# Fused attention kernel: other orders in the first turn, at the change of layers and inside each turn

## The edit

The first turn projects queries and keys first and values among them, and handles rotary groups two by two; the masks are made between them. At the change of layers, the exchange of the first group is issued ahead of the wait for, and the load of, the output projection's weights. The two steps of the token shift leave the attention of the turn before and go into the feed-forward of the turn before that. In the feed-forward the second matmul of squared norms goes behind the first linear product, and the second gate and linear product swap places. In the attention ScalarE's first copy of turned probabilities goes ahead of the fifth softmax unit instead of behind it.

```diff
@@ -1218,7 +1218,7 @@
 
         shift_ready = signal("shift_ready", 3)
         made = sem("wn_made")
-        EDGES, MASKS, COLUMNS, SPREAD = 5, 8, 10, 11
+        EDGES, COLUMNS, SPREAD, MASKS = 5, 7, 8, 11
         q_col_negated = sem("wn_q_col_negated")
         carried = signal("carried", 2)
         v_done = signal("v_done", SUB)
@@ -1276,6 +1276,10 @@
         def now(eng, signal, turn, k=None):
             eng.wait_ge(signal.sem, signal.at(turn, k))
 
+        def is_first(turn):
+
+            return isinstance(turn, int) and turn == 0
+
         def is_key(j):
 
             return j // 2 % 2
@@ -1335,9 +1339,9 @@
                     load(rope[32 * r:32 * r + 32, :, :],
                          a["rope"][r % 2, :, :, bass.ds(chunk * CHUNK, CHUNK)].rearrange("f r t -> r f t"), rope_in.sem)
 
-            def exchange_halves(turn):
-
-                for g in range(GROUPS):
+            def exchange_halves(turn, first=0, end=GROUPS):
+
+                for g in range(first, end):
                     now(sp, raw_ready, turn, 2 * g + 2)
                     sp.sem_inc(sp_turn, 1)
 
@@ -1358,9 +1362,9 @@
             sp.sem_inc(wo_in.sem, wo_in.credit)
             load(qk_cols[:, :], a["layer_cols"][0, :, 0:2], wqkv_in.sem)
             load_rope(0, 0)
+            load(pairs[:, :, :], a["pairs"], consts_in)
             load(mask_loaded[:, :], a["mask"], consts_in)
             load(starts[:, :, :], a["starts"], consts_in)
-            load(pairs[:, :, :], a["pairs"], consts_in)
             load(mean_of[:, :], a["mean"], consts_in)
             load(ff_cols[:, :], a["layer_cols"][0, :, 2:20], ffn_in.sem)
             exchange_halves(0)
@@ -1378,9 +1382,10 @@
             load(qk_cols[:, :], a["layer_cols"][1, :, 0:2], wqkv_in.sem)
             rope_free(CHUNKS)
             load_rope(CHUNKS, 0)
+            exchange_halves(CHUNKS, 0, 1)
             sp.wait_ge(wo_done.sem, wo_done.at(CHUNKS - 1))
             load_parts(to_wo, to_w1, wo_in.sem)
-            exchange_halves(CHUNKS)
+            exchange_halves(CHUNKS, 1)
             sp.wait_ge(x_out.sem, x_out.at(CHUNKS - 1))
             load_parts(to_w1, LAYER_WEIGHTS, ffn_in.sem)
             load(ff_cols[:, :], a["layer_cols"][1, :, 2:20], ffn_in.sem)
@@ -1410,7 +1415,10 @@
 
             def values(n, w):
 
-                if w == 0:
+                if is_first(n):
+                    now(pe, raw_ready, n, w + 1)
+                    now(pe, raw2_ready, n, w + 1)
+                elif w == 0:
                     now(pe, shift_ready, n)
                 for kt in range(KT):
                     last = product_of_parts(nc, ps[:, 2 + w, :], shifted_x(kt, w),
@@ -1420,7 +1428,12 @@
 
             def project(n, j):
 
-                if j < 4:
+                if is_first(n):
+                    if j == 0:
+                        now(pe, shift_ready, n)
+                    elif j >= 4:
+                        now(pe, v_ready, n, j - 3)
+                elif j < 4:
                     now(pe, v_ready, n, j + 1)
                 else:
                     now(pe, raw_ready, n, j - 3)
@@ -1552,22 +1565,19 @@
                 for j in range(FFT - 1):
                     if j >= 2:
                         now(pe, ge_ready, n, j - 1)
-                    elif next_made is not None:
-                        if j == 0:
-                            now(pe, raw_ready, next_made, 5)
-                            now(pe, raw2_ready, next_made, 5)
-                        else:
-                            now(pe, rk_ready, next_made, 3)
-                    for bank, first, done in ((2 + j % 2, FF, g_done), (4 + j % 2, 0, a_done)):
-                        if j < 2 and bank >= 4 and next_made is not None:
-                            if j == 0:
-                                sum_squares(next_made, 1)
-                            now(pe, raw_ready, next_made, 7 + j)
-                            now(pe, raw2_ready, next_made, 7 + j)
+                    gate, linear = (2 + j % 2, FF, g_done), (4 + j % 2, 0, a_done)
+                    for bank, first, done in (linear, gate) if j == 1 else (gate, linear):
+                        if j < 2 and next_made is not None:
+                            if j == 1 and bank < 4:
+                                now(pe, rk_ready, next_made, 3)
+                            now(pe, raw_ready, next_made, bank + 3)
+                            now(pe, raw2_ready, next_made, bank + 3)
                         if j >= 2 and bank >= 4:
                             now(pe, hidden_ready, n, j - 1)
                         at = first + j * P
                         up_product(bank, lambda r, kt: w1[:, r, kt, at:at + P], first=(at == FF)).then_inc(done.sem, 1)
+                    if j == 0 and next_made is not None:
+                        sum_squares(next_made, 1)
                     if j == 1 and next_made is not None:
                         spread_norms(next_made, 1)
                 now(pe, hidden_ready, n, FFT - 2)
@@ -1627,19 +1637,20 @@
                     spread_norms(n + 1, 0)
                 feed_forward(n, ffn_in.at(layer, 0), n + 1 if more else None)
 
-            for w in range(SUB):
-                values(0, w)
-            pe.wait_ge(consts_in, 16 * N_CONSTS)
             for j in range(4):
                 project(0, j)
+            values(0, 0)
+            values(0, 1)
+            pe.wait_ge(consts_in, 16 * N_CONSTS)
             sum_squares(0, 0)
+            values(0, 2)
+            values(0, 3)
+            pe.wait_ge(made, SPREAD)
+            spread_norms(0, 0)
             for j in range(4, 2 * PAIRS):
                 project(0, j)
-            pe.wait_ge(made, SPREAD)
-            spread_norms(0, 0)
             sum_squares(0, 1)
             spread_norms(0, 1)
-            now(pe, unit_ready, 0)
             for d in range(EARLY // 2):
                 first_scores(0, d)
             with pe.Fori(0, CHUNKS - 1) as n:
@@ -1714,14 +1725,17 @@
                     v.scalar_tensor_tensor(kT[:, first:first + 2, recent], ps[:, rk_banks(g), :], INV_NORM_MAX,
                                            with_cos[:, slots(g), :], ALU.min, ALU.mult).then_inc(unit_ready.sem, 1)
 
-            def queries_and_keys(n):
-                for g in range(GROUPS):
-                    with_cosines(n, g)
-                    with_sines(n, g)
-                    rotate(n, g)
-                    scale_unit(n, g)
-
-            def queries_and_keys_and_feed_forward(n):
+            def queries_and_keys(n, masks):
+                for pair in ((0, 1), (2, 3)):
+                    for step in (with_cosines, with_sines, rotate):
+                        for g in pair:
+                            step(n, g)
+                    if pair == (0, 1):
+                        masks()
+                    for g in pair:
+                        scale_unit(n, g)
+
+            def queries_and_keys_and_feed_forward(n, ahead):
 
                 sum_squares(n)
                 with_cosines(n + 1, 1)
@@ -1734,9 +1748,13 @@
                 scale_unit(n + 1, 0)
                 scale_unit(n + 1, 1)
                 with_cosines(n + 1, 2)
+                if ahead is not None:
+                    shift_high(*ahead)
                 hidden_tile(n, 0)
                 with_sines(n + 1, 2)
                 with_cosines(n + 1, 3)
+                if ahead is not None:
+                    shift_low(*ahead[0:2])
                 hidden_tile(n, 1)
                 rotate(n + 1, 2)
                 hidden_tile(n, 2)
@@ -1865,11 +1883,11 @@
                                            ff_cols[:, 16 + ot:17 + ot], mid[:, ot, 1:CHUNK + 1],
                                            ALU.add, ALU.add).then_inc(x_out.sem, 1)
 
-            def transform(n, chunk, layer, more=True):
+            def transform(n, chunk, layer, ahead=None, more=True):
                 middle(n, chunk, more)
                 dve.wait_ge(ffn_in.sem, ffn_in.at(layer, 0))
                 if more:
-                    queries_and_keys_and_feed_forward(n)
+                    queries_and_keys_and_feed_forward(n, ahead)
                 else:
                     sum_squares(n)
                     scale_centred(n)
@@ -1889,29 +1907,32 @@
             shift_high(0, 0, 0)
             shift_low(0, 0)
             dve.wait_ge(filled, 3)
-            dve.wait_ge(consts_in, 16 * N_CONSTS)
-            v.tensor_scalar(mask[:, :], mask_loaded[:, :], -1.0, None, ALU.mult).then_inc(made, 1)
-            v.tensor_scalar(mask_first[:, WINDOW:2 * WINDOW], mask_loaded[:, WINDOW:2 * WINDOW], -1.0, None, ALU.mult)\
-                .then_inc(made, 1)
-            v.memset(mask_first[:, 0:WINDOW], -MASKED).then_inc(made, 1)
             v.tensor_reduce(spread_cols[:, 0:1], m["ident"][:, 0:P:32], AX, ALU.add).then_inc(made, 1)
             v.tensor_reduce(spread_cols[:, 1:2], m["ident"][:, 16:P:32], AX, ALU.add).then_inc(made, 1)
             dve.wait_ge(made, COLUMNS)
```

(44 more changed lines are left out.)

## What the kernel has to compute

```python
def _layer(x, wqkv, qs, ksc, wo, lg, lb, w1, b1, w2, b2):
    h = shift_token(x)                      # second half of the channels comes from the token before
    q, k, v = jnp.split(h @ wqkv, 3, axis=-1)
    ...
    q = l2norm(q) * qs
    k = l2norm(k) * ksc
    q, k = rotary_xpos(q, k)                # x*cos*scale + rotate_half(x)*sin*scale
    o = local_attention(q, k, v)            # masked softmax over this window and the one before
    x = x + o @ wo
    h = shift_token(x)
    h = (h - mu) / jnp.sqrt(var + 1e-05) * lg + lb
    a, g = jnp.split(h @ w1 + b1, 2, axis=-1)
    x = x + (a * jax.nn.gelu(g, approximate=False)) @ w2 + b2
```

## Baseline

| | us |
|---|---|
| measured, median of 3 | 1842.94 (1842.74 to 1843.44) |
| the profiled execution, its own time | 1844.27 |
| span of its profile | 1842.5 |
| TensorE matmul busy | 1642.9 (89%) |
| VectorE busy | 1272.8 (69%) |
| ScalarE busy | 1111.0 (60%) |
| GpSimd busy | 589.2 (32%) |

### Profiler output for the unedited kernel

One profiled execution on the slowest core, in us unless ns is written; L12 is line 12 of the kernel. 1 busy time (PEld: TensorE's weight loads), 2 busy tenths in 40 slices (PEclk: granted clock), 3 DMA queues, 4 the chain that ended last, 5 costly groups with the idle time before them and its releaser, 6 DMA issues. The chain is left out here.

```text
span 1842.5 us, 35022 instructions
## 1 busy us (share of the span) xinstructions
PE 1642.9 (89%) x11012; PEld 884.5 (48%) x11128; DVE 1272.8 (69%) x2814; ACT 1111.0 (60%) x2406; POOL 589.2 (32%) x791
## 2 busy tenths in 40 slices
PE   3569999959999999999998999999999999788996
PEld 2534444415455454454553535445454454434665
DVE  7744544346868768677694876867769678439986
ACT  4824343436676667666675756766667666537773
POOL 0437575603325133142340513315134142410000
PEclk9889999979999999999999999999999999899998
DMA  3741313141221202213132221221312213410100
GB/s 100 201 133 52 104 52 98 47 103 36 58 46 23 63 17 57 46 23 68 23 81 58 76 58 23 57 46 23 68 23 46 46 27 80 81 35 23 61 32 35
DMA packets 77302, 107.13 MB, mean 58 GB/s; under 512 B 10856, under 2 KB 52920, under 8 KB 76984
## 3 DMA queue, kind: packets, MB, share of 16 engines
q1 hardware_dynamic: 75064, 102.16, 21.9%
q0 software_dynamic: 2176, 4.19, 1.3%
HBM read 57.70 MB, written 14.90 MB: 39 GB/s over the span
## 5 line engine op out<-in xcount | busy, mean ns | idle before, releaser
L2090 POOL TENSOR_SCALAR norm_work<-norm_work,inv_sums 128x256 f32<-128x256 f32 x512 | 259.0, 519 | 229.6 <-DVE inv_sums L1770 228.8
L1980 ACT ACTIVATE norm_work<-masked,neg_top 128x256 f32<-128x256 f32 x512 | 255.1, 499 | 91.0 <-DVE neg_top L1762 81.0
L2098 POOL TENSOR_TENSOR wide<-hidden,wide 128x512 bf16<-128x512 f32 x80 | 108.4, 1355 | 568.0 <-ACT wide L2024 568.0
L1762 DVE CUSTOM_DVE_ANT_0 masked<-banks,mask 128x256 f32<-128x256 f32 x496 | 188.2, 419 | 20.8 <-PE banks L1465 12.8
L1483 PE MATMUL banks<-ident,norm_work 128*128 128x128 f32 x1024 | 154.4, 283 | 26.3 <-POOL norm_work L2090 16.9
L100 PE MATMUL banks<-oT,layer_parts 128*128 128x512 bf16 x448 | 170.6, 381 | 0.8
L99 PE MATMUL banks<-oT,layer_parts 128*128 128x512 bf16 x432 | 164.7, 381 | 4.3 <-issue 2.3
L98 PE MATMUL banks<-oT,layer_parts 128*128 128x512 bf16 x432 | 165.0, 382 | 3.9 <-DVE oT L1835 3.9
L1483 PEld LDWEIGHTS banks<-ident,norm_work 128*128 128x128 f32 x1024 | 111.0, 141 | 77.1 <-POOL norm_work L2090 30.4
L1499 PE MATMUL banks<-wide,V 128*64 128x128 f32 x2048 | 140.5, 279 | 0.0
L1690 DVE TENSOR_TENSOR with_cos<-raw,rope 128x1024 f32<-128x1024 f32 x64 | 92.6, 1446 | 56.1 <-ACT raw L1946 56.1
(11 more groups left out here) (332 smaller groups left out, 3563.3 us busy)
## 6 DMA issues: line engine op xcount, KB each, us to landing
halves_swapped<-raw SPq DMA_DIRECT2D x256, 128.0 KB, 2.3
rope<-in_rope SPq DMA_DIRECT2D x64, 256.0 KB, 4.8
late<-in_weights SPq DMA_DIRECT2D x16, 523.0 KB, 5.2
next_layer<-late SPq DMA_DIRECT2D x16, 261.5 KB, 3.9
tk_x<-in_x SPq DMA_DIRECT2D x8, 512.0 KB, 4.2
layer_parts<-lags SPq DMA_DIRECT2D x8, 512.0 KB, 7.8
gate_branch<-ACC SPq DMA_DIRECT2D x8, 512.0 KB, 3.1
end_loads<-in_x SPq DMA_DIRECT2D x8, 512.0 KB, 3.9
```

Source lines behind the costliest of these rows:

```text
L1762: v.tensor_tensor_reduce(masked(u, e), ps[:, bank, at:at + 2 * WINDOW], mask_first[:, :] if first and w == 0 else mask[:, :], 1.0, -MASKED ...
L1980: f(probs[:, u % (DEEP + 1), e, :], masked(u, e), ACT.Exp, scale=-1.0, bias=neg_top[:, u % DEEP, e:e + 1], accum_out=sums[:, w, h:h + 1]). ...
L2090: g.tensor_scalar(probs[:, u % (DEEP + 1), e, :], probs[:, u % (DEEP + 1), e, :], inv_sums[:, w, 2 * p + e:2 * p + e + 1], 1.0, ALU.mult, ...
L2098: g.tensor_tensor(hh[:, LO, j, :], hidden[:, j % 2, :], hh[:, HI, j, :], ALU.subtract)\
```

## On the chip

The kernel needs nearly the same time, 0.36% less.

| | before | after |
|---|---|---|
| measured, median, us | 1843.70 | 1837.43 |
| the profiled execution, its own time | 1844.27 | 1837.32 |
| span of its profile | 1842.5 | 1835.5 |
| TensorE matmul busy | 1642.9 (89%) | 1646.5 (90%) |
| VectorE busy | 1272.8 (69%) | 1271.0 (69%) |

The ratio of after to before is 0.9964, 95% interval 0.9957 to 0.9972: 6 to 7 us less, where 20 were forecast. (The median of before is of the runs taken beside those of after; alone it was 1842.94.)

A forecast was written before the change was run, and what follows sets the result against it. The prediction took TensorE to bound the turns. First turn 9, change of layers 8 and steady turns 3 summed to 20 us less, from 1842.9 to 1823 us, 8 in 10 between 1812 and 1832.

The forecast's parts named there:

- First turn: Start of the kernel: queries and keys projected ahead of values, groups worked by pair, bring the first mask near 407, 9 us less.
- Change of layers: Where layers change: the exchange issued at once cuts VectorE's 8.45 us stand to under 2, 8 us less with TensorE's clock.
- TensorE's lowered clock: Where layers change: about 1.5 us in which TensorE ran on a lowered clock would be given back.
- New wait at the second hidden tile: Feed-forward, every turn: the low shift part, 1.20 us, delays that tile, so the fourth linear product waits 1.9 us.
- 1.0 us saved at the squared norms: Feed-forward, every turn: the 1.0 us wait before the second squared norms goes, as the linear product covers it.
- The rest of the steady turn: Every turn: gains and the new wait net 0.2 us less in each of 14 turns, 3 us in all.
- the waits before turned probabilities: Attention, every turn: about 1.6 us of waits, halved by the earlier copy and a VectorE free of the shift.
- The strongest way to the other side: Two shift steps cost TensorE 1.6 us each turn, 22 us; first turn gains half; about 1848 us; slower had chance 0.02.

## Afterwards

### Why the prediction was right in direction and wrong in size

The main cause of the outcome: two delays that occur once were removed, and then about half of what that won was lost in the steady turns, where the token shift was moved into the feed-forward and a product put in front of the squared norms. With only the exchange at the change of layers issued early, the kernel took 1834.99 us against 1845.25, with only the new first turn 1836.56 against 1845.25. From the start of the first turn to the mark of the last (the mark is a small VectorE operation that opens each turn's second half) they win 8.86 and 9.07 us, 17.9 together; the whole change wins 7.6. Most of the difference of 10.3 us went into turns that grew from 75.6 and 75.35 us to 76.1, 7.7 us in all, and into the turn with the change of layers, which took 77.12 us where it took 75.57 with the early exchange alone. About 1 us is left: these traces differ by up to half a us even where the code is the same (the old first turn took 77.8 us in one and 77.3 in another). With the token shift put back into the attention and all the rest kept, the kernel took 1827.21 us against 1845.65, a ratio of 0.9902 and so 18 us less, and the turns were 75.6 and 75.35 us again.

**First turn, forecast 9 us less.** Right: the first mask came at 407.87 us where 407 was forecast and 417.01 was before. The first turn fell from 77.8 to 69.1 us. The exchanges left 5.3 us sooner (382.71 instead of 388.00) where 6 was forecast. How the rest divides between the pairs of groups and the later masks, no run shows.

**Change of layers, forecast 8 us less.** Right in size: with the exchange alone that turn fell from 83.80 to 75.57 us. The mechanism is shown for 6.7 us of it: VectorE's wait for the exchange fell from 8.45 to 1.71 us. The forecast put 1.5 us on TensorE's lowered clock. The granted clock, 0.89 over the 15 us around the wait before, was 1.00 over the same stretch after, and 1.5 us is what is left of the gain, but no run takes the clock apart from the rest. In the whole change only 6.7 us show at this place. That turn lost 1.55 us against the kernel with the exchange alone, two to three times what another turn lost; with the shift put back it took 75.99 us. Why it lost more was not followed up.

**New wait at the second hidden tile, forecast 1.9 us.** Right in mechanism, and it measured 1.6: VectorE does the low part of the token shift, 1.21 us, right before that tile. By the forecast, with 1.0 us saved at the squared norms, TensorE should start the second feed-forward product 0.9 us later in each turn. It starts 34.90 us after the turn's mark (555.79 less 520.89) instead of 33.98 (563.21 less 529.23), 0.92 later.

**The rest of the steady turn: the failed step.** The prediction halved the waits before turned probabilities (the transposed softmax results), 1.6 us a turn, since VectorE would be free of the shift there and ScalarE's copy comes earlier, and counted the 0.8 us as won. It put the sum at 0.2 us less per turn, though its own terms (1.0 less, 1.9 more, 0.8 less) give 0.1 us more. Measured: 0.5 us more in each turn of the first layer and 0.75 in the second. Those waits fell from 11.5 to 8.5 us over seven turns, 0.4 us a turn. In time, the attention paid back 0.92 - 0.48 = 0.4 us in the first layer and 0.2 in the second, not 0.8. Two things were missed.

1. Waits of TensorE do not add up to the length of the turn; the chain that feeds it sets that. In the second turn the waits that the profile lists for TensorE are 3.32 us before and 3.35 after, and the turn is 0.49 us longer. The windows view of that turn, before and then after, gives the stretch, its length, and the busy times of TensorE, its weight loads, VectorE, ScalarE and GpSimd with their instructions. TensorE's idle time (length less busy time) grows by 0.1 us, and 0.4 us more count as busy for the same 548 matmuls, so most of the loss stands in no wait of the list:

```profile
529.23:604.86 75.63, 72.20 (x548) 37.83 (x553) 56.90 (x132) 50.86 (x119) 24.21 (x39) 1.00 0.19 42
520.89:597.01 76.12, 72.59 (x548) 37.59 (x553) 56.65 (x133) 50.65 (x119) 22.89 (x39) 1.00 0.19 41
```

The chain runs from the second squared norms through ScalarE's norms and GELU, VectorE's hidden tiles and rotary steps, its first mask, the softmax and GpSimd's scaling to the turning of the fifth unit's probabilities. These are the second squared norms, the first mask and the fifth unit's turning before, and then after:

```profile
548.08 1.06 PE L1438 MATMUL banks<-end_loads,pairs 128*32 128x512 f32 x8 [1.01 <-ACT end_loads L1947]
567.79 0.42 DVE L1762 CUSTOM_DVE_ANT_0 masked<-banks,mask 128x256 f32<-128x256 f32 x1
578.16 0.65 PE L1483 MATMUL banks<-ident,norm_work 128*128 128x128 f32 x4 [0.72 <-POOL norm_work L2090]
...
540.15 1.06 PE L1451 MATMUL banks<-end_loads,pairs 128*32 128x512 f32 x8
560.86 0.43 DVE L1780 CUSTOM_DVE_ANT_0 masked<-banks,mask 128x256 f32<-128x256 f32 x1
570.31 0.65 PE L1496 MATMUL banks<-ident,norm_work 128*128 128x128 f32 x4 [0.65 <-POOL norm_work L2117]
```

Less the mark of the turn (529.23 before, 520.89 after), and with the two kernels that have one of the two moves alone, in us:

| | squared norms | first mask | fifth unit turned | the same in the second layer | turns |
|---|---|---|---|---|---|
| before | 18.85 | 38.56 | 48.93 | 48.66 | 75.6 and 75.35 |
| the changed kernel with the shift in its old place | 19.26 | 38.83 | 48.94 | 48.68 | 75.6 and 75.35 |
| the changed kernel with the old product order | 18.85 | 39.55 | 49.01 | 49.00 | 75.7 |
| after | 19.26 | 39.97 | 49.42 | 49.41 | 76.1 |

The chain got longer twice. The squared norms ran 0.4 us later, as a linear product of 1.3 us stood where a wait of 1.0 had been; alone, this brings the first mask 0.3 us later and the fifth unit no later at all. The shift steps in the feed-forward alone bring the first mask 1.0 us later. Together it is 1.4 us. Putting ScalarE's copy back left the turn at 76.1 us: 8.1 us of waits over 14 turns went from GpSimd's name to ScalarE's.

2. The shift cost the attention less than the two moves cost the feed-forward. Taking it out of the attention brought back 0.92 of those 1.41 us by the fifth turned unit in the first layer and 0.65 in the second; from there to the turn's end the distance stays at 0.49 and 0.75 us, which is what the turns grew by. Among what the shift had cost there was GpSimd's time: its 512 scalings took 259.0 us before and 239.4 after. In the second turn two of them that ran during the low shift step (578.16 us, 1.20 us long) took 1.73 us, their like after 0.93:

```profile
578.44 1.73 POOL L2090 TENSOR_SCALAR norm_work<-norm_work,inv_sums 128x256 f32<-128x256 f32 x2 [0.41 <-DVE inv_sums L1770]
...
569.25 0.93 POOL L2117 TENSOR_SCALAR norm_work<-norm_work,inv_sums 128x256 f32<-128x256 f32 x2 [0.40 <-DVE inv_sums L1788]
```

Both moves are needed for the whole loss. As long as the shift stood in the attention, a first mask 0.3 us later cost nothing. With the shift gone from there that slack is gone too, and the product order costs its full 0.4 us: 49.42 against 49.01 in the first layer, 49.41 against 49.00 in the second.

A low shift step placed one tile later, behind the second hidden tile, is no cure: the kernel took 1847.15 us against 1845.65, with turns of 76.8 us. TensorE then waited at three tiles, 1.95 us in all. So the loss is not one unlucky place but VectorE work put where VectorE leads the chain.

**The strongest way to the other side,** 1.6 us lost per turn, did not come: the loss was a third to a half of that.

### What to carry to other kernels

When an engine is busy 95% of a stretch, its short waits still can't be added up as gains. First follow the chain through the engines that feed it, and see whether a reordering moves that chain's own instructions later, as here a product put in front of squared norms did. Here VectorE idled for 1.96 us ahead of the first hidden tile, and the high shift step, 0.9 us with its edge, fitted in. The low step of 1.2 us between the tiles brought every later tile 1.1 us later, and 1.8 us or more where it stood one tile further on. A delay that costs nothing today may do so only because another one hides it: the 0.4 us of the product order came out when the shift left the attention. In this case gains at single events (a first turn, a change of layers) were forecast within 1 us from a walk through one timeline, while a loss of 0.5 us in each of 14 turns is as large as they are, so the steady turn deserves the more careful sum.

### What the runs showed of the hardware

In these traces a VectorE operation on two f32 tensors in SBUF that started during a GpSimd split of hidden values made hardly any progress until the split had ended. In the changed kernel the rotary product at 546.56 us took 2.19 us, and its like 1.22 us when GpSimd was idle. GpSimd's split had begun just before, in its timeline:

```profile
546.26 1.41 POOL L2125 TENSOR_TENSOR wide<-hidden,wide 128x512 bf16<-128x512 f32 x1 [30.02 <-ACT wide L2053]
```

546.26 + 1.41 is 547.67, and the product ends at 548.75, 1.08 us after that. The kernel before has the same delay in this step (2.18 us), so it is no part of the change. The kernel with the low shift step placed later shows the same at another place (2.17 us, ending 1.07 us after a split's end), while the hidden tiles, which read one operand from a bank, kept their 0.74 us. The Trainium skill, page "SBUF — State Buffer", section "SBUF: two separate sides", says that a VectorE operation with two SBUF inputs and a GpSimd operation that reads SBUF contend for one shared pair of ports, that whichever starts first holds it for the whole instruction, and that "the other fully blocks"; the trace agrees, with both numbers above. It goes the other way round too: a single scaling of GpSimd that started 0.28 us into the low shift step took 1.27 us, where the middle one of all 512 took 0.48. So moving a step of 1.2 us can also cost more, by pushing a neighbour onto a GpSimd operation. With the low step placed later this cost 0.96 us at one rotary step, and gave 0.3 us back at the next (1.21 us instead of 1.51); the 0.66 us left are the 0.7 us by which the turn, at 76.8 us, was longer than the changed kernel's 76.1.
